# Block-masked attention: the mask of key blocks 0 to 11 in twelve spare rows of the stacks

## What was changed

Twelve of the 13 spare rows of each head now hold mask: row 51 + r of the k stack is 1 where the key lies in block r (a copy of the one-hot rows), and row 51 + r of the q stack is the mask of key block r for that query's block. They are filled by transfers of SyncE in the preparation stage, 2 for the k stack and 16 for the q stack, and the stage ends only when these have landed. In the second pass the separate mask products remain only for `jj` = 3 (key blocks 12 to 15); those of `jj` = 0, 1 and 2 are gone. The first pass reads the same rows. `load_rows` now takes the half of a sequence as an argument: the preparation stage loads only the first half of the first sequence, and the attention stages load the three others at their start; in `causal_attention`, another layer that shares the helper, they are issued between the row copies of the first quads.

```diff
-def load_rows(sp, scratch, stacks, written, stacked, b):
+def load_rows(sp, scratch, stacks, written, stacked, b, part):
 
     for k in range(2):
         for half in range(2):
             sp.wait_ge(written[k][half], 16 * len(PRODUCT_RUNS) * (b + 1))
-    for part in range(2):
-        pairs = slice(b * HEADS // 2 + 4 * part, b * HEADS // 2 + 4 * part + 4)
-        for k, stack in enumerate(stacks):
-            rows = scratch[k][:, :, b * SEQ:(b + 1) * SEQ].rearrange("(h d) r t -> (d r) h t", d=DH)
-            for h in range(2):
-                heads = rows[:, 8 * part + h:8 * part + 8:2, :]
-                for lo, hi, at in ((0, TOP_AT, 0), (TOP_AT, ROWS, TOP_AT + 3)):
-                    sp.dma_start(stack[64 * h + at:64 * h + at + hi - lo, pairs, :],
-                                 heads[lo:hi]).then_inc(stacked[2 * b + part], 16)
+    pairs = slice(b * HEADS // 2 + 4 * part, b * HEADS // 2 + 4 * part + 4)
+    for k, stack in enumerate(stacks):
+        rows = scratch[k][:, :, b * SEQ:(b + 1) * SEQ].rearrange("(h d) r t -> (d r) h t", d=DH)
+        for h in range(2):
+            heads = rows[:, 8 * part + h:8 * part + 8:2, :]
+            for lo, hi, at in ((0, TOP_AT, 0), (TOP_AT, ROWS, TOP_AT + 3)):
+                sp.dma_start(stack[64 * h + at:64 * h + at + hi - lo, pairs, :],
+                             heads[lo:hi]).then_inc(stacked[2 * b + part], 16)
 
 
 def narrow_prepare(nc, c, w, tables, q_stack, k_stack, v, diag, stacked, parts):
@@ -1584,7 +1583,7 @@
                     store_rows(sp, scratch, parts, written, k, g)
                 if g == 1:
                     sp.wait_ge(cleared, all_cleared)
-                    load_rows(sp, scratch, (q_stack, k_stack), written, stacked, 0)
+                    load_rows(sp, scratch, (q_stack, k_stack), written, stacked, 0, 0)
 
         return scratch, written, split
 
@@ -1592,6 +1591,8 @@
 QUADS = NARROW // 4
 PAIRS = NARROW // 2
 TOP_AT = 32
+MASK_AT = 51
+MASK_ROWS = 12
 VDH = DH + 1
 BVDH = 2 * DH + 1
 
@@ -1722,8 +1723,9 @@
             for k in range(2):
                 sp.wait_ge(split[k], 5 * CHUNKS)
                 store_rows(sp, scratch, parts, written, k, CHUNKS - 1)
-            load_rows(sp, scratch, (q_stack, k_stack), written, stacked, 1)
             for n in range(QUADS):
+                if n < 3:
+                    load_rows(sp, scratch, (q_stack, k_stack), written, stacked, (n + 1) // 2, (n + 1) % 2)
                 sp.wait_ge(taken, at_item["tops", n] + 1)
                 for h in range(2):
                     sp.dma_start(out=q_stack[top_rows(h), 2 * n:2 * n + 2, :], in_=staged[top_rows(h), :, :]).then_inc(
@@ -2007,6 +2009,7 @@
         v_ready, tok_ready, diag_step, sums_ready = sem("v"), sem("tok"), sem("diag"), sem("sums")
         heads_ready, mask_done, mask_step, spread, mask_copied = (
             sem("heads"), sem("mask_done"), sem("mask_step"), sem("spread"), sem("mask_copied"))
+        masks_moved, hot_ready, hot_moved = sem("masks_moved"), sem("hot"), sem("hot_moved")
         block = ctx.enter_context(nc.Block())
 
         @block.tensor
@@ -2068,7 +2071,7 @@
                                 "p (r h) t b -> p h t r b", h=2)[:, h]
                             act.copy(dst, src[:, h, m]).then_inc(mask_copied, 1)
 
-            act.copy(hot[:, :], consts[:, :]).then_inc(cleared, 1)
+            act.copy(hot[:, :], consts[:, :]).then_inc(hot_ready, 1)
             for g in range(CHUNKS):
                 for k in range(2):
                     act.wait_ge(projected, 3 * g + k + 1)
@@ -2098,6 +2101,7 @@
                 dve.tensor_scalar(masked[:, :], c.bank(1)[:, 0:2 * NBLK], SCALE / BLK ** 2, 0.01, ALU.mult,
                                   ALU.is_le).then_inc(mask_step, 1)
                 dve.wait_ge(mask_step, 3 * b + 1)
+                wait_from(dve, masks_moved, 16 * 8 * b)
                 dve.tensor_scalar(far[:, :, :], masked[:, :].rearrange("p (b o) -> p b o", o=1).to_broadcast(
                     [P, 2 * NBLK, BLK]), FAR, None, ALU.mult).then_inc(mask_step, 1)
                 for hf in range(2):
@@ -2148,13 +2152,35 @@
 
         @block.sync
         def _(sp):
+            def mask_rows(h):
+                return slice(64 * h + MASK_AT, 64 * h + MASK_AT + MASK_ROWS)
+
+            def move_masks(b):
+
+                sp.wait_ge(mask_step, 3 * b + 2)
+                for h in range(2):
+                    for slot in range(4):
+                        first = 64 * h + NBLK * slot
+                        sp.dma_start(q_stack[mask_rows(h), b * HEADS // 2 + slot:(b + 1) * HEADS // 2:4, :],
+                                     far[first:first + MASK_ROWS, :, :].rearrange("p (f b) i -> p f (b i)", f=2)
+                                     ).then_inc(masks_moved, 16)
+
+            sp.wait_ge(hot_ready, 1)
+            for h in range(2):
+                sp.dma_start(k_stack[mask_rows(h), :, :],
+                             hot[0:MASK_ROWS, 0:SEQ].rearrange("p (o i) -> p o i", o=1).to_broadcast([MASK_ROWS, PAIRS, SEQ])
+                             ).then_inc(hot_moved, 16)
             for g in range(CHUNKS):
                 for k in range(2):
                     sp.wait_ge(split[k], 5 * g + 5)
                     store_rows(sp, scratch, parts, written, k, g)
                 if g == 1:
-                    sp.wait_ge(cleared, 3)
-                    load_rows(sp, scratch, (q_stack, k_stack), written, stacked, 0)
+                    sp.wait_ge(cleared, 2)
+                    load_rows(sp, scratch, (q_stack, k_stack), written, stacked, 0, 0)
+                    move_masks(0)
+            move_masks(1)
+            sp.wait_ge(hot_moved, 32)
+            sp.wait_ge(masks_moved, 16 * 8 * BATCH)
 
         return scratch, written
 
@@ -2308,7 +2334,8 @@
 
         @block.sync
         def _(sp):
-            load_rows(sp, scratch, (q_stack, k_stack), written, stacked, 1)
+            for b, part in ((0, 1), (1, 0), (1, 1)):
+                load_rows(sp, scratch, (q_stack, k_stack), written, stacked, b, part)
 
         @block.tensor
         def _(pe):
@@ -2367,10 +2394,11 @@
                 q = slice(iq * 2 * P, (iq + 1) * 2 * P)
                 for s in range(2):
                     at, keys = s * 2 * P, slice((2 * jj + s) * P, (2 * jj + s + 1) * P)
+                    inside = (2 * jj + s + 1) * P <= MASK_ROWS * BLK
                     for h in range(2):
-                        pe.matmul(out[h][:, at:at + 2 * P], k_stack[rows_of(h), gp, keys],
-                                  q_stack[rows_of(h), gp, q], start=True, stop=False)
-                    for h in range(2):
+                        mm = pe.matmul(out[h][:, at:at + 2 * P], k_stack[rows_of(h), gp, keys],
+                                       q_stack[rows_of(h), gp, q], start=True, stop=inside)
+                    for h in range(0 if inside else 2):
                         far = mask_t[rows_of(h), b, m // 2, 2 * (m % 2) + p, 4 * iq:4 * iq + 4].rearrange(
                             "p (b o) -> p b o", o=1).to_broadcast([64, 4, BLK])
                         mm = pe.matmul(out[h][:, at:at + 2 * P], onehot[rows_of(h), keys], far,
```

## The program it belongs to

```python
def _L2_attn_ref(x, wq, wk, wv, wo):      # NH = 16 heads, BS = 64, THRESH = 0.01, SCALE = D ** -0.5
    ...
    q, k, v = (proj(wq), proj(wk), proj(wv))
    q_mean = q.reshape(b, NH, nb, BS, D).mean(axis=3)
    k_mean = k.reshape(b, NH, nb, BS, D).mean(axis=3)
    block_scores = jnp.einsum('bhid,bhjd->bhij', q_mean, k_mean) / np.sqrt(D)
    block_mask = block_scores > THRESH
    full_mask = jnp.broadcast_to(block_mask[:, :, :, None, :, None], (b, NH, nb, BS, nb, BS)).reshape(b, NH, s, s)
    eye = jnp.eye(s, dtype=bool)
    full_mask = full_mask | eye
    scores = jnp.einsum('bhid,bhjd->bhij', q, k) * SCALE
    scores = jnp.where(full_mask, scores, -jnp.inf)
    attn = jax.nn.softmax(scores, axis=-1)
    block_max = attn.reshape(b, NH, nb, BS, nb, BS).max(axis=(3, 5))
    smask = block_max > THRESH
    sfull = jnp.broadcast_to(smask[:, :, :, None, :, None], (b, NH, nb, BS, nb, BS)).reshape(b, NH, s, s) | eye
    attn = jnp.where(sfull, attn, 0.0)
    out = jnp.einsum('bhij,bhjd->bhid', attn, v)
    ...
    return out @ wo.T
```

## Baseline

| what | value |
| --- | --- |
| time, median of 3 runs | 2127.16 us (2125.13 to 2128.34) |
| time of the profiled execution | 2126.53 us |
| its span | 2124.7 us |
| granted TensorE clock, mean | 0.901 |
| TensorE busy (matmul) | 1718.8 us (81%) |
| VectorE busy | 1433.8 us (67%) |
| ScalarE busy | 1034.6 us (49%) |
| GpSimd busy | 166.8 us (8%) |

### One profiled run, no edit

How to read it: one execution, slowest core, us unless ns; L and a number is a source line. 1 busy time by engine, 2 the same in 40 slices (tenths; PEclk the granted TensorE clock), 3 DMA queues, 4 the chain that set the end, 5 groups by cost and what they waited for, 6 DMA issues and landing times. The chain is left out here.

```text
span 2124.7 us, 43296 instructions
## 1 busy us (share of the span) xinstructions
PE 1718.8 (81%) x17411; PEld 978.7 (46%) x17411; DVE 1433.8 (67%) x2796; ACT 1034.6 (49%) x1919; POOL 166.8 (8%) x144
## 2 busy tenths in 40 slices
PE   4535679998999299965599989999686698886998
PEld 2424334444444266643144555555453344444665
DVE  5788556656664567777988877781327888844766
ACT  4323256655664222232288877878421266672221
POOL 0000001201121110022000000000015000000000
PEclk9767789999999599986599999999887699997999
DMA  1000000000000000018100000000105500000001
GB/s 40 1 0 0 29 1 1 2 1 1 1 1 1 8 13 21 19 34 213 22 2 2 2 2 2 2 2 3 38 10 126 113 3 3 3 2 12 19 19 31
DMA packets 32339, 42.87 MB, mean 20 GB/s; under 512 B 3939, under 2 KB 23798, under 8 KB 32038
## 3 DMA queue, kind: packets, MB, share of 16 engines
q1 hardware_dynamic: 32166, 40.39, 7.7%
HBM read 26.55 MB, written 13.63 MB: 19 GB/s over the span
## 5 line engine op out<-in xcount | busy, mean ns | idle before, releaser
L2580 DVE TENSOR_REDUCE blm_tops<-psum 128x16 f32<-128x1024 f32 x256 | 301.5, 1219 | 50.9 <-PE psum L2346 50.1
L2500 ACT ACTIVATE blm_e<-psum 128x512 f32<-128x512 f32 x512 | 271.2, 603 | 35.0 <-PE psum L2376 34.2
L1874 ACT ACTIVATE cau_e<-psum 128x512 f32<-128x512 f32 (+1 forms) x320 | 160.5, 555 | 105.4 <-PE psum L1787 57.2
L982 ACT ACTIVATE wide_e<-psum,wide_minus_top 128x1024 f32<-128x1024 f32 x128 | 143.2, 1119 | 135.2 <-DVE wide_minus_top L1070 135.2
L1912 DVE TENSOR_REDUCE cau_tops<-psum 128x2 f32<-128x1024 f32 (+1 forms) x192 | 174.4, 952 | 23.9 <-PE psum L1755 14.5
L1070 DVE TENSOR_REDUCE wide_minus_top<-psum 128x1 f32<-128x1024 f32 x128 | 150.8, 1220 | 54.9 <-PE psum L886 54.9
L439 DVE SCALAR_TENSOR_TENSOR x_res<-psum,moe_comb,x_res 128x128 f32<-128x128 f32 x528 | 148.6, 344 | 37.2 <-PE psum L382 36.1
L886 PE MATMUL psum<-wide_kt,wide_qt 64*128 64x512 f32 x512 | 153.6, 657 | 23.8 <-ACT wide_e L982 13.4
L382 PEld LDWEIGHTS psum<-moe_w,moe_prod 128*128 128x128 f32 x1056 | 138.4, 191 | 62.9 <-issue 62.1
L1075 DVE COPY wide_et<-psum 128x512 f32<-128x512 f32 x128 | 88.5, 691 | 91.8 <-PE psum L902 87.8
L392 PE MATMUL psum<-x_norm_t,moe_w 128*128 128x512 f32 x264 | 137.9, 605 | 9.7 <-DMA moe_w<-in_l3f_weights_dram 8.9
(11 more groups left out here) (349 smaller groups left out, 2877.9 us busy)
## 6 DMA issues: line engine op xcount, KB each, us to landing
moe_w<-in_l1f_weights_dram SPq DMA_DIRECT2D x17, 193.5 KB, 2.4
rows_blk<-blk_ut SPq DMA_DIRECT2D x8, 384.0 KB, 5.0
rows_rot<-rot_parts SPq DMA_DIRECT2D x8, 384.0 KB, 4.7
moe_w<-in_l3f_weights_dram SPq DMA_DIRECT2D x16, 192.0 KB, 2.4
rows_blk<-blk_ut SPq DMA_DIRECT2D x8, 256.0 KB, 4.8
blk_q_stack<-rows_blk SPq DMA_DIRECT2D x8, 256.0 KB, 9.0
blk_k_stack<-rows_blk SPq DMA_DIRECT2D x8, 256.0 KB, 11.6
rows_rot<-rot_parts SPq DMA_DIRECT2D x8, 256.0 KB, 4.7
```

What stands on the lines that cost most here:

```text
L982: act.activation(e[h][:, :, :], score_ps(T, h), ACT.Exp, bias=minus_top[:, T, h:h + 1], accum_out=l[:, T, h:h + 1]).then_inc(exp_ready, 1)
L1874: act.activation(out[:, 0:width], second_ps[(unit + h) % 3][:, 0:width], ACT.Exp, scale=SCALE).then_inc(exp_done, 1)
L2500: act.activation(out, shared("exp", n, x, h), ACT.Exp, scale=SCALE).then_inc(exp_done, 1)
L2580: dve.tensor_reduce(tops[:, 2 * p:2 * p + 2, t, lo // BLK:(lo + BANK) // BLK], src.rearrange("p h (b j) -> p h b j", j=BLK), AX.X, ALU.max ...
```

## Expected

The prediction took TensorE's list to bound the seven quads before the change, and VectorE and ScalarE after it. It summed 2127 - 45 (seven quads) - 4 (last quad) + 5 (preparation) = 2083 us, range 2064 to 2104 us.

## Timing with the edit

Faster: a run takes 0.53% less time than it did.

The changed kernel takes 2116.32 us (median of 5 runs, 2113.73 to 2116.69) against 2127.16 us, a ratio of 0.9947 with a 95% interval of 0.9932 to 0.9961. That is 11 us faster (8 to 14). The prediction was 2083 us.

A forecast was written before the change was run, and what follows sets the result against it.

The forecast's parts named there:

- the second pass is limited by TensorE's list because TensorE is busy 91% of the time: Seven quads, 1051 to 1437.5 us: TensorE's list sets the pace, busy 352.8 of 386.5 us; VectorE and ScalarE 80%.
- the removed products cost 0.125 us each, 96 us in all and 84 in the stretch up to 1437.5 us: Second pass: removing 768 of 1,024 mask products saves TensorE 96 us, 84 in seven quads, leaving it 269 us.
- what is left is limited by VectorE at 91% busy: Seven quads after the change: limit passes to VectorE and ScalarE; VectorE at 91% gives 341 us, a gain of 45.
- The clock as a way to slower: Seven quads: clock falling to 0.65 stretches 269 us to 414, total 2160 us; slower by over 0.2% had chance 0.05.
- The last quad: Eighth quad, without first pass: TensorE busy 58.8 and ScalarE 56.7 of 63.5 us, leaving a gain of about 4 us.
- The preparation: Preparation stage: waits for eight mask transfers issued behind the row stores, partly offset by the half load leaving; costs 5 us.
- The fill: Fill at 993 to 1037 us: VectorE's, busy 42.4 of 44.3 us, and stays.

The follow-up runs named there:

- the other order: Changed kernel with TensorE's list reordered, the products with v ahead of the first-pass unit in each step: 2119.01 us, ratio 0.9974.

## Afterwards

### Why the prediction was wrong

The direction was right, and the size was not: 44 us were forecast and 11 measured (2083 us against 2116.32), outside the range. **The main cause of the measured outcome** is that the 768 removed mask products were worth far less time than the forecast gave them, and that over half of what they gave came back as waiting. Over the second pass TensorE's busy time fell by 30 us, from 411.3 to 381.1, where the forecast took off 96. Its idle time rose by 17 us, from 38.5 to 55.6. That leaves a gain of 13 us. Moving the mask cost the preparation 5.6 us of it, and another layer gave 1.2 us back: 9 us in the trace beside the 11 measured, the rest in stages whose code is the same.

The largest part of the new idle time is one wait. The second pass of a quad has 32 steps, and the products with v follow the even ones; steps with no extra work of another quad in or before them are called undisturbed here. A pair of an even and an odd step ends in a chain: the products with v end, ScalarE copies their result out of PSUM (0.59 us), and the next even step needs the copied bank. These are the score products of four kernels, with TensorE's idle time before them and what ended it: the kernel before, the changed kernel, the changed kernel with all remaining mask products removed as well, and the changed kernel with ScalarE's copy halved.

```profile
L2371 PE MATMUL psum<-blk_q_stack,blk_k_stack 64*128 64x256 bf16 x1024 | 129.9, 276 | 9.3 <-ACT blk_ut L2521 3.9 <-ACT blm_e L2500 3.3
L2399 PE MATMUL psum<-blk_q_stack,blk_k_stack 64*128 64x256 bf16 x1024 | 111.0, 281 | 20.1 <-ACT blk_ut L2549 12.9 <-ACT blm_e L2528 5.0 <-issue 1.0
L2399 PE MATMUL psum<-blk_q_stack,blk_k_stack 64*128 64x256 bf16 x1024 | 102.8, 279 | 28.5 <-ACT blk_ut L2549 23.6 <-ACT blm_e L2528 4.9
L2399 PE MATMUL psum<-blk_q_stack,blk_k_stack 64*128 64x256 bf16 x1024 | 110.6, 281 | 10.7 <-ACT blm_e L2528 3.9 <-ACT blk_ut L2549 3.9 <-issue 1.4
```

The wait for the copy (blk_ut) grew from 3.9 to 12.9 us with the change. With the last 128 pairs of mask products removed, which held the list for 13.7 us, it grew by another 10.7 us, and the kernel's time showed no difference. With half of the copy it was back at 3.9 us, and the kernel took 8 us less than the changed one. Point by point:

- That the second pass is limited by TensorE's list because TensorE is busy 91% of the time: half true. An undisturbed even step was (1.76 us, and 1.54 without its mask products), an undisturbed odd step was not: it takes 0.86 us with and without them.
- That the removed products cost 0.125 us each, 96 us in all and 84 in the stretch up to 1437.5 us: **this step failed first**, it is the term that was mis-sized. It divided a group's busy time by its count. In the timeline a pair of products, one for each head, follows the next after 0.107 to 0.11 us, so the 384 pairs held the list for 41 us, not 96. In that stretch, which the forecast took for seven quads and which ends at step 22 of the seventh, TensorE's busy time fell from 352.8 to 327.0 us, not to 269.
- That what is left is limited by VectorE at 91% busy: it went from 80% to 82% (307.4 of 374.9 us), and TensorE, at 87%, was still the busier. What limited next in the undisturbed steps was no engine's load but the chain through the copy. It fixes each undisturbed odd step at 0.86 us, whatever TensorE has to do in it; with ScalarE's copy halved and nothing taken from TensorE, these steps fell to 0.66 us. VectorE was close behind: its two first-pass units take 2.26 to 2.28 of the 2.40 us of two such steps.
- The sum per quad, from medians of steps: 48 pairs left the list, 5.1 us. The even steps give 3.0 of their 3.4 us. The odd steps of key tiles 2 and 3, where a third of the removed pairs was, give 0 of 1.7 us: three of the eight are held by the chain, two others gave 0.22 us each, and the three left grew by as much together. The steps that keep their mask products grow by 0.5 us, most of it in steps 3, 23 and 31, where the list now comes earlier to waits for the other engines. That leaves 2.4 us a quad, about 20 us for eight. Measured were 13.1.
- The clock as a way to slower: named as a fall over the whole stretch. It came as short falls. The mean granted clock of the second pass went from 0.99 to 0.97. Three falls that can be told apart lengthened their steps by 1.0, 1.5 and 1.2 us beyond the medians; the changed kernel has five, one of them twice as long, and the kernel before one. At 1.2 us for a short one and twice that for the long one, the five cost 7.2 us and the one before 1.2; the difference, an estimate of 6 us, would fill most of the gap between 20 and 13. The falls also bear on the busy time, which fell by 30 us where the pairs had held 41: 20.4 us of the second pass now ran at half clock and 3.4 before, an estimate of 8 us more busy time for the same work. No run changed the clock alone, so this part is argued and not shown.
- The last quad: a gain of 4 us was forecast, and it went from 48.8 to 47.4 us, with the longest fall of the clock in it.
- The preparation: 5 us of cost forecast, 5.6 measured in the trace, and with the mask rows moved and all products kept the kernel was 4 us slower than before. The fill: unchanged, as forecast. Not foreseen: 1.2 us gained in the other layer that shares the loading helper.

So the measured 11 us are 15 from the removed products, less 4 for moving the mask.

### What to carry to other kernels

Price a matmul by the distance between the starts of neighbouring ones in the timeline, not by the busy time or mean length of its group; here two products of 64 rows, on the two halves of the array, took the time of one. Before an engine's saving is taken for time, ask of each kind of step which wait ends it: a step whose length stays the same while the work in it differs (here odd steps with other key tiles) is held by a wait for something else, and removing work from it gives nothing. A chain through a buffer's release is shortened by the copy that frees it, and moving work to cover it is only free if nobody else waits for that work.

### What the runs showed of the hardware

The granted clock fell to half in the middle of the busy second pass, in which TensorE's busy share had gone from 91 to 87%. In the 14.8 us before the second of the falls TensorE was busy for 14.54 us. Busy time and granted clock of the changed kernel at the second and the fifth of the falls, and its TensorE timeline at the second:

```profile
1173.90:1177.30 3.40, 3.40 (x35) 1.40 (x34) 1.96 (x7) 2.28 (x5) 0.00 (x0) 0.63 0.00 0
...
1457.20:1464.00 6.80, 6.56 (x65) 2.76 (x66) 3.23 (x12) 4.27 (x8) 0.00 (x0) 0.57 0.00 0
```

```profile
1174.10 0.39 PE L2399 MATMUL psum<-blk_q_stack,blk_k_stack 64*128 64x256 bf16 x4
1174.42 1.64 PE L2414 MATMUL psum<-blm_e,blk_v 128*32 128x256 f32 x16
1175.99 0.61 PE L2399 MATMUL psum<-blk_q_stack,blk_k_stack 64*128 64x256 bf16 x4
```

Four score products take 0.39 us at 1174.10 and 0.61 us at 1175.99, and the sixteen products with v 1.64 us instead of 1.07. That is the lower of the two levels, 1.2 instead of 2.4 GHz. Over the second pass the mean granted clock was 0.99 in the kernel before, with the mask products put back, and in both kernels with half exponentials (one fall each, and none in the changed kernel with half exponentials). It was 0.97 in the changed kernel (five falls), with the half copy (four) and with the other order (seven), and 0.98 with no mask product at all (four). So the falls became more where products had been taken from TensorE, but not where ScalarE's exponentials had been halved as well. These are counts of one profiled run each; what sets the falls off was not tried.

A transfer of 48 KB from 12 partitions held SyncE for 0.8 us at its issue, twice as long as one of the row loads (0.43 us), so eight of them cost more queue time than the half load of eight transfers that they replaced.
